# Turning the mixer's output-projection columns on the vector engine instead of the tensor engine

## The chip, the cores and the metric

The kernel runs on one core of a Trainium2 chip. The metric is the device time of one execution in microseconds, the median of several runs. Before the change it is 2063.3 us (three runs, 2062.99 to 2064.85).

## The reference

One block of a perceiver-like model on x of 2 x 128 tokens x 1024 channels, all in float32: x plus a cross attention over 2 x 2048 context rows, then x plus a state-space mixer, then x plus a mixture of experts. The change is in the mixer alone:

```python
proj = input_states @ in_proj_w.T              # gate 4096, x 4096, B and C 128 each, dt 64
hBC = silu(causal conv of width 4 + bias)      # x, B, C
y   = scan over the 128 positions (64 heads of 64) + D * x
yg  = y * silu(gate)
yn  = norm_w * (yg * rsqrt(mean(yg * yg) + eps))
out = yn @ out_proj_w.T                        # out_proj_w is 1024 x 4096
```

## The kernel before

Each float32 matmul operand is split in a high part (fp32r) and a low part (the rest), and each product is made of three matmuls. ACT writes the high part, DVE or POOL subtracts it to get the low part. A weight matrix lies in memory with the contracted index along the row, so each tile of it has to be turned before it is split.

The mixer (`mixer_block`) runs 32 steps; step i handles 128 of the 4096 inner channels (two heads). Its operands are three weight tiles of 128 x 1024: rows of `in_proj` for x, rows for the gate, and the columns `out_proj[:, 128 i : 128 i + 128]`. The first two are loaded in four pieces, turned on DVE in blocks of 32 x 32 (`turn_x` L1282, `turn_gate` L1289) into `m.wt`, made high on ACT (`high_x` L1222, `high_gate` L1228) and low on DVE (`split_x` L1294) and on POOL (`split_gate` L1191). The columns are loaded by one DMA (`load_cols`, L1168) in runs of 512 bytes, turned on PE in two halves of four 128 x 128 transposes into the PSUM bank SBK (`turn_cols`, L1389), and each half is made high on ACT (`high_cols`, L1232) and low on DVE (`split_cols`, L1300), both reading PSUM. SBK is also the bank of the scan matmuls (`scan`, L1405 and L1406), which ACT reads with `exp` (L1245).

No scheduler orders the work: every engine has a hand-written list per step, and runs it in that order, waiting on semaphores. In step i:

- PE: transposes of x (L1398), `scan`, `project_x(i+1)`, first half of `turn_cols(i)`, `project_gate(i)`, second half, `mix_heads(i)` (L1414), `sum_products(i-1)` (12 matmuls through `accumulate`). Matmuls of the projections and of `sum_products` have the helper's lines L70 to L72.
- DVE: products with dt (`xdt`, L1319), `turn_gate(i+1)`, `turn_x(i+2)`, `convolve(i+1)` (three taps, L1308), `split_cols(i, 0)`, `make_x(i+1)` (L1313), `split_x(i+2)`, the gate's product `sg` (L1334), `YV` (L1336), `YG` (L1340), `split_cols(i, 1)`, `yn_lo` (L1343).
- ACT: `exp` (L1245), `high_gate(i+1)`, `high_x(i+2)`, `first_tap(i+1)` (L1236), `high_cols(i, 0)`, `tanh_of_x(i+1)` (L1241), the gate's tanh (L1256), `high_cols(i, 1)`, the square (L1261), `yn_hi` (L1264).
- POOL: `weigh(i)` (L1198, waits for `exp`), `split_gate(i+1)`, `scan_weights(i+1)` (two products, atri_hi and atri_lo, L1186), `add_squares(i)` (L1205, waits for the square).
- SP: the DMAs `load_gate(i+3)`, `load_x(i+4)` (L943, four each), `load_cols(i+2)`. They wait until the buffer they fill has been turned.

Of the kernel before, what the change touches and what calls it, by code (L numbers as in the profile page):

```python
# [14 lines left out]
ALU = mybir.AluOpType  # L15
ACT = mybir.ActivationFunctionType
AX = mybir.AxisListType
F32 = mybir.dt.float32
# [3 lines left out]
P = 128  # L22
BATCH, SEQ, DM = 2, 128, 1024
KD = DM // P
# [14 lines left out]
Q = 32  # L39
# [1089 lines left out]
def mixer_block(nc, sem, in_proj, out_proj, t, m):  # L1129
# [17 lines left out]
    def by_batch(ap):  # L1147
        return ap.rearrange("p (b s) -> p b s", b=BATCH)

    with nc.Block() as block:  # L1150
        @block.sync
        def _(sp):
            def load_x(i):
                if i < STEPS:
                    sp.wait_ge(turned_x, i - 1)
                    mixer_load_rows(sp, m, in_proj, i, 0, i % 2)

            def load_gate(i):
                if i < STEPS:
                    sp.wait_ge(turned_gate, i - 1)  # L1160
                    mixer_load_rows(sp, m, in_proj, i, 1, i % 2)

            def load_cols(i):
                if i < STEPS:
                    if i >= 2:
                        sp.wait_ge(cols_turned, 2 * i - 2)
                    src = out_proj.rearrange("(h p) i -> p h i", p=P)[:, :, i * P:(i + 1) * P]
                    sp.dma_start(m.nat_c[:, i % 2, :].rearrange("p (h i) -> p h i", h=KD), src).then_inc(cols_loaded[i % 2], 16)  # L1168

            load_cols(0)  # L1170
            load_x(2)
            load_gate(2)
            load_cols(1)
            load_x(3)
            for i in range(STEPS):
                load_gate(i + 3)
                load_x(i + 4)
                load_cols(i + 2)

        @block.gpsimd  # L1180
        def _(pool):
            def scan_weights(i):
                tri = bc(bc(t.tri[:, :].rearrange("p (x y l) -> p x y l", x=1, y=1), 1, BATCH), 2, 2)
                for dst, src in ((m.atri_hi, m.a_hi[:, :, :].bitcast(F32)), (m.atri_lo, m.a_lo[:, :, :])):
                    col = bc(src[:, :, 2 * i:2 * i + 2].rearrange("p b (j l) -> p b j l", l=1), 3, SEQ)
                    ins = pool.tensor_tensor(dst[:, :].rearrange("p (b j l) -> p b j l", b=BATCH, j=2), tri, col, ALU.mult)  # L1186
                ins.then_inc(atri_ready, 1)

            def split_gate(i):
                pool.wait_ge(hi_gate, i + 1)  # L1190
                pool.tensor_tensor(m.w_lo[:, i % 2, 1, :], m.wt[:, 1, :], m.w_hi[:, i % 2, 1, :].bitcast(F32),  # L1191
                                   ALU.subtract).then_inc(lo_gate, 1)

            def weigh(i):
                pool.wait_ge(exp_done, i + 1)
                ev = m.e[:, :].rearrange("p (b j l) -> p b j l", b=BATCH, j=2)
                gm = bc(m.gm[:, :, :].rearrange("p b (x l) -> p b x l", x=1), 2, 2)
                pool.tensor_tensor(m.mt[:, :].rearrange("p (b j l) -> p b j l", b=BATCH, j=2), ev, gm,  # L1198
                                   ALU.mult).then_inc(m_ready, 1)

            def add_squares(i):
                pool.wait_ge(squared, i + 1)
                if i:
                    pool.wait_ge(sq_added, i)
                pool.tensor_tensor(m.sumsq[:, :], m.sumsq[:, :], m.sq[:, :], ALU.add).then_inc(sq_added, 1)  # L1205

            scan_weights(0)
            split_gate(0)
            for i in range(STEPS):
                weigh(i)  # L1210
                if i + 1 < STEPS:
                    split_gate(i + 1)
                    scan_weights(i + 1)
                add_squares(i)

        @block.scalar
        def _(act):
            def high_x(i):
                act.wait_ge(turned_x, i + 1)
                if i >= 2:  # L1220
                    act.wait_ge(x_filled, i - 1)
                act.activation(m.w_hi[:, i % 2, 0, :], m.wt[:, 0, :], ACT.Copy).then_inc(hi_x, 1)  # L1222
# [4 lines left out]
                    act.wait_ge(gate_filled, i - 1)  # L1227
                act.activation(m.w_hi[:, i % 2, 1, :], m.wt[:, 1, :], ACT.Copy).then_inc(hi_gate, 1)  # L1228

            def high_cols(i, half):  # L1230
                act.wait_ge(cols_turned, 2 * i + half + 1)
                act.activation(m.w_hi[:, i % 2, 2, half * HALF:(half + 1) * HALF], SBK[:, :], ACT.Copy).then_inc(hi_cols, 1)  # L1232

            def first_tap(i):
                act.wait_ge(x_filled, i + 1)
# [7 lines left out]
            def step(i):  # L1243
                act.wait_ge(s_filled, i + 1)
                act.activation(m.e[:, :], SBK[:, :], ACT.Exp).then_inc(exp_done, 1)  # L1245
                if i + 1 < STEPS:
                    high_gate(i + 1)
                if i + 2 < STEPS:
                    high_x(i + 2)
                if i + 1 < STEPS:  # L1250
                    first_tap(i + 1)
                high_cols(i, 0)
                if i + 1 < STEPS:
                    tanh_of_x(i + 1)
                act.wait_ge(gate_filled, i + 1)
                act.activation(m.thg[:, :], GBK[:, 0:TOK], ACT.Tanh, scale=0.5).then_inc(tanh_g, 1)  # L1256
                high_cols(i, 1)
                act.wait_ge(yg_ready, i + 1)
                if i:
                    act.wait_ge(sq_added, i)  # L1260
                act.activation(m.sq[:, :], YG, ACT.Square).then_inc(squared, 1)  # L1261
                if i >= 2:
                    act.wait_ge(mixed, i - 1)
                act.activation(m.yn_hi[:, i % 2, :], YG, ACT.Copy, scale=m.normw[:, i:i + 1]).then_inc(yn_hi, 1)  # L1264

            high_x(0)
            high_gate(0)
            first_tap(0)
# [8 lines left out]
        def _(dve):  # L1277
# [16 lines left out]
                dve.tensor_tensor(m.w_lo[:, i % 2, 0, :], m.wt[:, 0, :], m.w_hi[:, i % 2, 0, :].bitcast(F32),  # L1294
                                  ALU.subtract).then_inc(lo_x, 1)

            def split_cols(i, half):
                at = (slice(None), i % 2, 2, slice(half * HALF, (half + 1) * HALF))
                dve.wait_ge(hi_cols, 2 * i + half + 1)
                dve.tensor_tensor(m.w_lo[at], SBK[:, :], m.w_hi[at].bitcast(F32), ALU.subtract).then_inc(lo_cols, 1)  # L1300

            def convolve(i):
                dve.wait_ge(tapped, i + 1)
# [11 lines left out]
            def step(i):  # L1315
# [9 lines left out]
                    turn_x(i + 2)  # L1325
                if i + 1 < STEPS:
                    convolve(i + 1)
                split_cols(i, 0)
                if i + 1 < STEPS:
                    make_x(i + 1)  # L1330
                if i + 2 < STEPS:
                    split_x(i + 2)
                dve.wait_ge(tanh_g, i + 1)
                dve.scalar_tensor_tensor(m.sg[:, :], m.thg[:, :], 1.0, GBK[:, 0:TOK], ALU.add, ALU.mult).then_inc(sg_ready, 1)  # L1334
                dve.wait_ge(y_filled, i + 1)
# [2 lines left out]
                dve.wait_ge(y_ready, i + 1)  # L1338
                dve.wait_ge(sg_ready, i + 1)
                dve.tensor_tensor(YG, YV, m.sg[:, :], ALU.mult).then_inc(yg_ready, 1)  # L1340
                split_cols(i, 1)
                dve.wait_ge(yn_hi, i + 1)
                dve.scalar_tensor_tensor(m.yn_lo[:, i % 2, :], YG, m.normw[:, i:i + 1], m.yn_hi[:, i % 2, :].bitcast(F32),  # L1343
                                         ALU.mult, ALU.subtract).then_inc(yn_lo, 1)
# [24 lines left out]
        def _(pe):  # L1369
# [9 lines left out]
                    pe.wait_ge(yn_lo, i)  # L1379
                project(pe, t, m, GBK[:, 0:TOK], 1, i % 2).then_inc(gate_filled, 1)  # L1380

            def turn_cols(i, half):
                if half:
                    pe.wait_ge(lo_cols, 2 * i + 1)
                else:
                    pe.wait_ge(cols_loaded[i % 2], 16 * (i // 2 + 1))
                    pe.wait_ge(exp_done, i + 1)
                for r in range(4):
                    mm = pe.transpose(SBK[:, r * P:(r + 1) * P], m.nat_c[:, i % 2, (4 * half + r) * P:(4 * half + r + 1) * P],  # L1389
                                      t.ident[:, :])  # L1390
                mm.then_inc(cols_turned, 1)

            def turn_x(i):
                pe.wait_ge(xs_ready, i + 1)
                if i:
# [5 lines left out]
            def scan(i):  # L1401
                pe.wait_ge(atri_ready, i + 1)
                if i:
                    pe.wait_ge(lo_cols, 2 * i)
                pe.matmul(SBK[:, :], t.after[:, :], m.atri_hi[:, :], start=True, stop=False)  # L1405
                pe.matmul(SBK[:, :], t.after[:, :], m.atri_lo[:, :], start=False, stop=True).then_inc(s_filled, 1)  # L1406

# [8 lines left out]
                mm.then_inc(y_filled, 1)  # L1416

            def sum_products(i):
                pe.wait_ge(lo_cols, 2 * i + 2)
                pe.wait_ge(yn_lo, i + 1)  # L1420
                accumulate(pe, t, m, m.yn_hi[:, i % 2, :], m.yn_lo[:, i % 2, :], i % 2, i == STEPS - 1).then_inc(mixed, 1)

# [2 lines left out]
            for i in range(STEPS):  # L1425
                turn_x(i)
                scan(i)
                if i + 1 < STEPS:
                    project_x(i + 1)
                turn_cols(i, 0)  # L1430
                project_gate(i)
                turn_cols(i, 1)
                mix_heads(i)
                if i:
                    sum_products(i - 1)
# [424 lines left out]
def program(nc, x, ctx_1024, mask, Wq, Wk, Wv, Wo, in_proj_w, conv_w, conv_b, A_log, dt_bias, D, norm_w,  # L1860
            out_proj_w, gate_w, w1, w2, shared_w1, shared_w2, out):
    with ExitStack() as whole:
# [95 lines left out]
        with ExitStack() as stack:  # L1958
# [4 lines left out]
            m.nat = sb("nat", [P, 2, 2, DM])  # L1963
            m.nat_c = sb("nat_c", [P, 2, DM])
            m.wt = sb("wt", [P, 2, DM])
            m.w_hi = sb("w_hi", [P, 2, 3, DM], F32R)
            m.w_lo = sb("w_lo", [P, 2, 3, DM], F32R)
            m.vec_rows = sb("vec_rows", [XB + 2, 6 * P])
# [116 lines left out]
```

## Time and profile before

| | |
|---|---|
| median of the runs | 2063.3 us |
| profiled execution: device time | 2062.8 us |
| profiled execution: span of the page | 2061.1 us |
| busy share of the span | PE 95%, PEld 84%, DVE 67%, ACT 43%, POOL 42% |
| mixer's 32 steps | about 832 to 1190 us from the span's start |
| one full step | 11.12 us |

The page gives busy shares over the whole span; the mixer has its own balance, so the time is read from its stretch. A row of the timeline gives the start in us, the duration, the engine, the line, the operation and its tiles, and in brackets how long the engine stood idle before and whom it waited for. Successive operations of an engine overlap by some hundredths of a microsecond, so steps are measured from start to start.

### The profile page before, as it was taken

How to read it: one execution, taken by the hardware profiler on the slowest of the kernel's cores; microseconds unless marked ns; L12 is line 12 of the kernel's file. 1: busy time of each engine (PE TensorE's matmuls, PEld its weight loads, DVE VectorE, ACT ScalarE, POOL GpSimd, SP SyncE). 2: the span in 40 equal slices, each digit the busy share in tenths (PEclk: the TensorE clock that was granted, in tenths of full speed). 3: DMA queues.
4: the chain of work that ended last, by engine and by line, in shares of the span. 5: the costliest groups of instructions: out<-in, count | busy, mean ns of one | idle time of the engine just before them, and what ended most of it. 6: DMA issues, size and time to landing. Idle time of an engine off the chain costs nothing. (4 is left out here: it accounts for less than half of the span.)

```text
span 2061.1 us, 32231 instructions
## 1 busy us (share of the span) xinstructions
PE 1955.2 (95%) x11848; PEld 1734.0 (84%) x11848; DVE 1373.0 (67%) x2433; ACT 894.3 (43%) x1367; POOL 874.2 (42%) x444
## 2 busy tenths in 40 slices
PE   7999999799999985899999969999999999999998
PEld 6989989688988974899999948888888888888887
DVE  5353443345354355778778658888888888888886
ACT  5343443334344343455555434444444444444443
POOL 0011121011111201455655516666666666666664
PEclk9999999899999996999999969999999999999999
DMA  7311111221111113555555279999999999999990
GB/s 219 98 31 42 37 36 52 62 60 43 42 37 33 36 31 96 140 143 142 144 140 148 62 133 213 225 185 190 191 194 186 190 181 201 188 197 188 190 190 21
DMA packets 335194, 254.36 MB, mean 123 GB/s; under 512 B 52245, under 2 KB 325719, under 8 KB 335033
## 3 DMA queue, kind: packets, MB, share of 16 engines
q1 hardware_dynamic: 335032, 252.25, 58.6%
q8 instruction: 97, 1.59, 0.4%
q14 instruction: 65, 0.52, 0.1%
HBM read 251.14 MB, written 1.05 MB: 122 GB/s over the span
## 5 line engine op out<-in xcount | busy, mean ns | idle before, releaser
L1708 POOL TENSOR_TENSOR f_w_lo<-f_wt,f_w_hi 128x1024 fp32r<-128x1024 f32 x198 | 542.9, 2742 | 302.7 <-ACT f_w_hi L1725 302.3
L900 PE MATMUL bank<-t_xn_both,f_w_hi 128*128 128x512 f32 x1584 | 557.9, 393 | 2.0 <-DVE f_w_lo L1775 1.7
L901 PE MATMUL bank<-t_xn_both,f_w_lo 128*128 128x256 f32 x1584 | 447.6, 283 | 0.0
L900 PEld LDWEIGHTS bank<-t_xn_both,f_w_hi 128*128 128x128 f32 x1584 | 298.5, 188 | 67.9 <-DVE f_w_lo L1775 2.4
L1725 ACT ACTIVATE f_w_hi<-f_wt 128x1024 fp32r<-128x1024 f32 x297 | 301.7, 1046 | 4.6 <-DVE f_wt L1761 3.0
L901 PEld LDWEIGHTS bank<-t_xn_both,f_w_lo 128*128 128x128 f32 x1584 | 300.3, 190 | 3.7
L1761 DVE STREAM_TRANSPOSE f_wt<-f_nat 128x512 f32<-128x512 f32 x396 | 255.1, 683 | 9.0 <-PEq L1461 9.0
L328 POOL TENSOR_TENSOR a_w_lo<-a_w_nat,a_w_hi 128x1024 fp32r<-128x1024 f32 x31 | 74.9, 2417 | 250.8 <-ACT a_w_hi L375 250.8
L1730 ACT ACTIVATE bank<-f_gate 128x256 f32<-128x256 f32 x99 | 38.4, 388 | 312.6 <-DVE f_gate L1780 312.6
L70 PE MATMUL bank<-t_xn_both,m_w_hi 128*128 128x256 f32 (+1 forms) x536 | 154.4, 288 | 1.6 <-DVE m_w_lo L1294 1.6
L71 PE MATMUL bank<-f_w_lo,f_a_hi 128*128 128x512 f32 x396 | 154.6, 390 | 0.0
L72 PE MATMUL bank<-f_w_hi,f_a_lo 128*128 128x512 f32 x396 | 154.4, 390 | 0.0
L70 PE MATMUL bank<-f_w_hi,f_a_hi 128*128 128x512 f32 x396 | 154.3, 390 | 0.0
L71 PE MATMUL bank<-t_xn_both,m_w_hi 128*128 128x256 f32 (+1 forms) x536 | 151.2, 282 | 0.0
L72 PE MATMUL bank<-t_xn_both,m_w_lo 128*128 128x256 f32 (+1 forms) x536 | 151.2, 282 | 0.0
L1780 DVE TENSOR_REDUCE f_gate<-bank 128x256 f32<-128x512 f32 x99 | 68.4, 691 | 122.3 <-PE bank L901 117.3
L70 PE MATMUL bank<-a_wv_hi,a_ctx_hi 128*128 128x256 f32 x512 | 145.0, 283 | 0.3 <-DVE a_v_lo L547 0.3
L72 PE MATMUL bank<-a_wv_hi,a_ctx_lo 128*128 128x256 f32 x512 | 145.0, 283 | 0.0
L71 PE MATMUL bank<-a_wv_lo,a_ctx_hi 128*128 128x256 f32 x512 | 144.9, 283 | 0.0
L316 POOL TENSOR_TENSOR a_wk_lo<-a_kv_nat,a_wk_hi 128x512 fp32r<-128x512 f32 x16 | 21.1, 1317 | 278.2 <-ACT a_wk_hi L359 277.9
L542 DVE TENSOR_TENSOR a_k_lo<-bank,a_k_hi 128x512 fp32r<-128x512 f32 x64 | 44.3, 692 | 122.3 <-ACT a_k_hi L399 122.3
L1770 DVE STREAM_TRANSPOSE f_wt<-f_nat_c 128x1024 f32<-128x1024 f32 x99 | 122.2, 1234 | 0.0
(290 smaller groups left out, 4668.1 us busy)
## 6 DMA issues: line engine op xcount, KB each, us to landing
f_nat<-in_L_ffn_w SPq DMA_DIRECT2D x352, 256.0 KB, 7.1
m_nat<-in_L_attn_in_proj_w SPq DMA_DIRECT2D x256, 128.0 KB, 3.0
f_nat_c<-in_L_ffn_w SPq DMA_DIRECT2D x64, 512.0 KB, 11.6
a_w_nat<-in_L_xattn_Wo SPq DMA_DIRECT2D x32, 512.0 KB, 3.5
m_nat_c<-in_L_attn_out_proj_w SPq DMA_DIRECT2D x32, 512.0 KB, 4.2
f_nat_c<-in_L_ffn_w SPq DMA_DIRECT2D x32, 384.0 KB, 8.4
f_nat<-in_L_ffn_shared_w SPq DMA_DIRECT2D x44, 256.0 KB, 9.9
a_p<-in_L_xattn_Wq SPq DMA_DIRECT2D x16, 512.0 KB, 6.2
```

The lines of the kernel that those rows point to most:

```text
L70: pe.matmul(out, sh, mh, start=first and i == 0, stop=False)
L71: pe.matmul(out, sh, ml, start=False, stop=False)
L72: mm = pe.matmul(out, sl, mh, start=False, stop=last and i == n - 1)
L328: pool.tensor_tensor(wo_split(u, False), a.w_nat[:, :], wo_split(u, True).bitcast(F32), ALU.subtract).then_inc(wo_lo, 1)
L542: dve.tensor_tensor(a.k_lo[:, at], k_bank(h, c)[:, :], a.k_hi[:, at].bitcast(F32), ALU.subtract).then_inc(k_lo, 1)
L900: pe.matmul(bank[:, :], f.w_hi[:, s, w, at], t.xn_both[:, k, :, :].rearrange("p v s -> p (v s)"), start=k == 0, stop=False)
L901: mm = pe.matmul(bank[:, 0:TOK], f.w_lo[:, s, w, at], t.xn_hi[:, k, :], start=False, stop=k == KD - 1)
L1708: pool.tensor_tensor(f.w_lo[:, at.par, w, :], f.wt[:, at.par, w, :], f.w_hi[:, at.par, w, :].bitcast(F32), ALU.subtract).then_inc(lo_done, 1)
L1725: act.activation(f.w_hi[:, at.par, w, :], f.wt[:, at.par, w, :], ACT.Copy).then_inc(hi_done, 1)
L1761: ins = dve.transpose(to[:, 2 * e:2 * e + 2], f.nat[:, at.slot, n:n + 2, :].rearrange("p c (k h) -> p c k h", k=KD))
L1770: dve.transpose(f.wt[:, at.par, 2, :].rearrange("p (b h) -> p b h", h=Q), f.nat_c[:, at.chunk, :, jj * Q:(jj + 1) * Q]).then_inc(cols_turn ...
L1780: dve.tensor_reduce(to, bank[:, :].rearrange("p (v s) -> p s v", v=2), AX.X, ALU.add).then_inc(added, 1)
```

## The change

The columns are loaded in four pieces by quarter of the inner channels: piece a holds channels 32 a to 32 a + 31 of the step in partitions 32 a to 32 a + 31, as 32 runs of 32 values (128 bytes) per partition. SP issues pieces 0, 2 and 1, ACT issues piece 3 at the end of its step. DVE turns the whole tile by one 32 x 32-block transpose into a new SBUF tile `wt_c`, ACT makes all of it high with one activation, and POOL makes it low. PE's transposes are gone, and with them both halves of `high_cols` and `split_cols`; `scan(i)` waits for `exp` of the step before instead of the last `split_cols`.

```diff
+    def load_col_quad(eng, i, a):
+        src = out_proj.rearrange("(b p) i -> p b i", p=Q)[:, :, i * P + a * Q:i * P + (a + 1) * Q]
+        to = m.nat_c[a * Q:(a + 1) * Q, i % 2, :].rearrange("p (b i) -> p b i", i=Q)
+        eng.dma_start(to, src).then_inc(cols_loaded[i % 2], 16)
@@ SP
-                        sp.wait_ge(cols_turned, 2 * i - 2)
-                    src = out_proj.rearrange("(h p) i -> p h i", p=P)[:, :, i * P:(i + 1) * P]
-                    sp.dma_start(m.nat_c[:, i % 2, :].rearrange("p (h i) -> p h i", h=KD), src).then_inc(cols_loaded[i % 2], 16)
+                        sp.wait_ge(cols_turned, i - 1)
+                    for a in (0, 2, 1):
+                        load_col_quad(sp, i, a)
@@ POOL
+            def split_cols(i):
+                pool.wait_ge(hi_cols, i + 1)
+                pool.tensor_tensor(m.w_lo[:, i % 2, 2, :], m.wt_c[:, :], m.w_hi[:, i % 2, 2, :].bitcast(F32),
+                                   ALU.subtract).then_inc(lo_cols, 1)
...
                 add_squares(i)
+                split_cols(i)
@@ ACT
+            def high_cols(i):
+                act.wait_ge(cols_turned, i + 1)
+                if i >= 2:
+                    act.wait_ge(mixed, i - 1)
+                act.activation(m.w_hi[:, i % 2, 2, :], m.wt_c[:, :], ACT.Copy).then_inc(hi_cols, 1)
+            def load_last_quad(i):
+                if i < STEPS:
+                    if i >= 2:
+                        act.wait_ge(cols_turned, i - 1)
+                    load_col_quad(act, i, 3)
...
-                high_cols(i, 0)
                 if i + 1 < STEPS:
                     tanh_of_x(i + 1)
                 act.wait_ge(gate_filled, i + 1)
                 act.activation(m.thg[:, :], GBK[:, 0:TOK], ACT.Tanh, scale=0.5).then_inc(tanh_g, 1)
-                high_cols(i, 1)
+                high_cols(i)
...
                 act.activation(m.yn_hi[:, i % 2, :], YG, ACT.Copy, scale=m.normw[:, i:i + 1]).then_inc(yn_hi, 1)
+                load_last_quad(i + 2)
@@ DVE
+            def turn_cols(i):
+                if i:
+                    dve.wait_ge(lo_cols, i)
+                dve.wait_ge(cols_loaded[i % 2], 64 * (i // 2 + 1))
+                dve.transpose(m.wt_c[:, :].rearrange("p (b h) -> p b h", h=Q),
+                              m.nat_c[:, i % 2, :].rearrange("p (b i) -> p b i", i=Q)).then_inc(cols_turned, 1)
...
                     convolve(i + 1)
-                split_cols(i, 0)
                 if i + 1 < STEPS:
                     make_x(i + 1)
                 if i + 2 < STEPS:
                     split_x(i + 2)
+                turn_cols(i)
                 dve.wait_ge(tanh_g, i + 1)
...
                 dve.tensor_tensor(YG, YV, m.sg[:, :], ALU.mult).then_inc(yg_ready, 1)
-                split_cols(i, 1)
                 dve.wait_ge(yn_hi, i + 1)
@@ PE
                 if i:
-                    pe.wait_ge(lo_cols, 2 * i)
+                    pe.wait_ge(exp_done, i)
...
-                turn_cols(i, 0)
                 project_gate(i)
-                turn_cols(i, 1)
                 mix_heads(i)
```

## Rows read from the trace of the kernel before

**Rows 1.** Stretches: us, busy time (instructions) of each engine, PEclk, DMA share, GB/s

```profile
842.00:848.00 6.00, 4.68 (x37) 4.22 (x36) 4.90 (x9) 3.15 (x6) 2.75 (x3) 1.00 0.42 125
1000.00:1050.00 50.00, 49.84 (x368) 46.20 (x367) 39.20 (x66) 26.80 (x45) 29.55 (x23) 1.00 0.52 139
1008.00:1011.00 3.00, 3.00 (x16) 2.41 (x15) 2.74 (x6) 0.77 (x3) 0.74 (x1) 1.00 0.61 175
```

**Rows 2.** Timeline of PE around both groups of column transposes of one step

```profile
1003.17 0.28 PE L72 MATMUL bank<-t_xn_both,m_w_lo 128*128 128x256 f32 x1
...
1003.85 0.28 PE L71 MATMUL bank<-t_xn_both,m_w_hi 128*128 128x256 f32 x1
...
1006.30 0.28 PE L71 MATMUL bank<-t_xn_both,m_w_hi 128*128 128x256 f32 x1
1006.42 0.28 PE L72 MATMUL bank<-t_xn_both,m_w_lo 128*128 128x256 f32 x1
...
1007.23 0.39 PE L1414 MATMUL bank<-m_mt,m_xdt 128*128 128x128 f32 x2
```

**Rows 3.** Timeline of DVE, the same step and the start of the next

```profile
1000.22 0.49 DVE L1319 TENSOR_TENSOR m_xdt<-bank,m_dth 128x128 f32<-128x128 f32 x2 [0.31 <-PE bank L1398]
1000.63 1.23 DVE L1289 STREAM_TRANSPOSE m_wt<-m_nat 128x1024 f32<-128x1024 f32 x1
1001.78 1.20 DVE L1282 STREAM_TRANSPOSE m_wt<-m_nat 128x1024 f32<-128x1024 f32 x1
1004.57 1.51 DVE L1308 SCALAR_TENSOR_TENSOR m_z<-bank,m_convw,m_z 128x254 f32<-128x254 f32 x3 [1.58 <-ACT m_z L1236]
1006.00 0.68 DVE L1300 TENSOR_TENSOR m_w_lo<-bank,m_w_hi 128x512 fp32r<-128x512 f32 x1
1006.60 0.41 DVE L1313 SCALAR_TENSOR_TENSOR m_xs<-bank,m_z 128x256 f32<-128x256 f32 x1
1006.93 1.60 DVE L1294 TENSOR_TENSOR m_w_lo<-m_wt,m_w_hi 128x1024 fp32r<-128x1024 f32 x1
1008.45 0.41 DVE L1334 SCALAR_TENSOR_TENSOR m_sg<-m_thg,bank 128x256 f32<-128x256 f32 x1
...
1009.63 0.68 DVE L1300 TENSOR_TENSOR m_w_lo<-bank,m_w_hi 128x512 fp32r<-128x512 f32 x1
1010.53 0.48 DVE L1343 SCALAR_TENSOR_TENSOR m_yn_lo<-bank,m_normw,m_yn_hi 128x256 fp32r<-128x256 f32 x1 [0.23 <-ACT m_yn_hi L1264]
1011.34 0.49 DVE L1319 TENSOR_TENSOR m_xdt<-bank,m_dth 128x128 f32<-128x128 f32 x2 [0.32 <-PE bank L1398]
```

**Rows 4.** Timeline of ACT, the same step

```profile
1001.89 1.06 ACT L1228 ACTIVATE m_w_hi<-m_wt 128x1024 fp32r<-128x1024 f32 x1 [0.61 <-DVE m_wt L1289]
...
1006.11 0.39 ACT L1241 ACTIVATE bank<-m_z 128x256 f32<-128x256 f32 x1 [1.09 <-DVE m_z L1308]
...
1009.75 0.39 ACT L1261 ACTIVATE m_sq<-bank 128x256 f32<-128x256 f32 x1 [1.73 <-DVE bank L1340]
```

**Rows 5.** Timeline of POOL, the same step

```profile
1001.36 1.31 POOL L1198 TENSOR_TENSOR m_mt<-m_e,m_gm 128x512 f32<-128x512 f32 x1 [1.51 <-ACT m_e L1245]
1003.03 2.40 POOL L1191 TENSOR_TENSOR m_w_lo<-m_wt,m_w_hi 128x1024 fp32r<-128x1024 f32 x1 [0.37 <-ACT m_w_hi L1228]
1005.40 1.04 POOL L1186 TENSOR_TENSOR m_atri_hi<-t_tri,m_a_hi 128x512 fp32r<-128x512 f32 x1
1006.40 1.04 POOL L1186 TENSOR_TENSOR m_atri_lo<-t_tri,m_a_lo 128x512 fp32r<-128x512 f32 x1
1010.22 0.74 POOL L1205 TENSOR_TENSOR m_sumsq<-m_sumsq,m_sq 128x256 f32<-128x256 f32 x1 [2.78 <-ACT m_sq L1261]
```

**Rows 6.** One line each, whole span: duration ns min/median/max, first and last start

```profile
L1770 DVE STREAM_TRANSPOSE f_wt<-f_nat_c x99: 1200/1234/1239, 1232.5 to 2042.7; 128x1024 f32<-128x1024 f32 x99
L1294 DVE TENSOR_TENSOR m_w_lo<-m_wt,m_w_hi x32: 1215/1593/1608, 820.2 to 1162.7; 128x1024 fp32r<-128x1024 f32 x32
L1168 SPq DMA_DIRECT2D m_nat_c<-in_L_attn_out_proj_w x32: 384/384/437, 817.8 to 1163.2; - x32
```

More of the change, by code:

```diff
@@ L1228, in high_gate @@
                 act.activation(m.w_hi[:, i % 2, 1, :], m.wt[:, 1, :], ACT.Copy).then_inc(hi_gate, 1)
-            def high_cols(i, half):
-                act.wait_ge(cols_turned, 2 * i + half + 1)
-                act.activation(m.w_hi[:, i % 2, 2, half * HALF:(half + 1) * HALF], SBK[:, :], ACT.Copy).then_inc(hi_cols, 1)
+            def high_cols(i):
[8 more added lines that the diff above has]
+                    load_col_quad(act, i, 3)
             def first_tap(i):
@@ L1264, in step @@
                 act.activation(m.yn_hi[:, i % 2, :], YG, ACT.Copy, scale=m.normw[:, i:i + 1]).then_inc(yn_hi, 1)
+                load_last_quad(i + 2)
+            load_last_quad(0)
+            load_last_quad(1)
             high_x(0)
@@ L1295, in split_x @@
                                   ALU.subtract).then_inc(lo_x, 1)
[L1297 to L1300, printed above, removed]
+            def turn_cols(i):
[4 more added lines that the diff above has]
+                              m.nat_c[:, i % 2, :].rearrange("p (b i) -> p b i", i=Q)).then_inc(cols_turned, 1)
             def convolve(i):
@@ L1380, in project_gate @@
                 project(pe, t, m, GBK[:, 0:TOK], 1, i % 2).then_inc(gate_filled, 1)
[L1382 to L1391, printed above, removed]
             def turn_x(i):
@@ L1418, in sum_products @@
             def sum_products(i):
-                pe.wait_ge(lo_cols, 2 * i + 2)
+                pe.wait_ge(lo_cols, i + 1)
                 pe.wait_ge(yn_lo, i + 1)
@@ L1965, in program @@
             m.wt = sb("wt", [P, 2, DM])
+            m.wt_c = sb("wt_c", [P, DM])
             m.w_hi = sb("w_hi", [P, 2, 3, DM], F32R)
```

## The prediction

> **What bounds the kernel now.** I read the stretches first, because a busy share over the whole span says nothing of the mixer. In a stretch of full mixer steps PE is busy 49.84 of 50 us and DVE 39.20, with the clock at 1.00 [rows 1]. One step lasts 11.12 us (1011.34 - 1000.22, xdt to xdt) [rows 3]. So PE is the bound, and work taken off PE looks like time won. The second question is how far behind PE the next round of waits is. DVE's timeline answers it: a busy share of 78% hides that DVE cannot use its idle time. Before the convolution it stands idle 1.58 us for ACT, before yn_lo 0.23 us for ACT, and only 0.32 us at the start of a step is spent waiting for PE [rows 3]. ACT in turn waits for DVE before high_gate (0.61 us), before the tanh of x (1.09 us) and before the square (1.73 us) [rows 4]. DVE and ACT thus form a closed round, xdt to the next xdt, in which PE takes part only by that 0.32 us. Without it the round is 11.12 - 0.32 = 10.80 us long; it is only 3% shorter than PE's.
>
> **What PE gives up.** The first group of transposes lies between the L72 matmul at 1003.17 and the L71 matmul at 1003.85, which without it would be two matmul slots (0.12 us each, 1006.30 to 1006.42) apart: 0.68 - 0.23 = 0.45 us. The second lies between 1006.42 and 1007.23: 0.81 - 0.12 = 0.69 us, with the wait for split_cols in it [rows 2]. PE's own round falls by 1.14 us to 9.98 us. If nothing else were in the way that would be 30 x 1.14 = 34 us. (30 of the 32 steps have the full lists of DVE and ACT; I count the last two, which lose and win parts of the lists, at nothing in sum, with 2 us to either side.)
>
> **What DVE and ACT get.** I build the new round from xdt = 0, start to start.
> - Up to the convolution nothing changes: xdt, turn_gate, turn_x, and ACT's high_gate, high_x and first_tap give 4.35 us (1004.57 - 1000.22) [rows 3], and the tanh of x starts at 5.89 (1006.11 - 1000.22) [rows 4]. PE comes earlier than before, but this stretch is set by ACT behind turn_gate.
> - The first split_cols goes. It started at 1006.00 and kept DVE 0.60 us, but it lay beside the tanh [rows 3, 4]: make_x needs that, so it starts at 5.89 + 0.39 + 0.05 for the signal = 6.33 instead of 6.38. Gain 0.05 us, not 0.60.
> - split_x at 6.33 + 0.33 = 6.66. It took 1.52 us start to start (1006.93 to 1008.45), of it 0.38 us a delay; more below.
> - turn_cols is new here, ahead of sg. Nearest rows: the 128 x 1024 transposes of the same form, 1.23 us long, 1.15 start to start (1000.63 to 1001.78) [rows 3], and 1200 to 1239 ns in the third stage [rows 6]. I take 1.15; with its signal at worst 1.24. Its waits cost nothing: the piece was asked for two steps earlier, and lo_cols of the step before comes at about 2.4 of this step (below), turn_cols at 8.
> - sg, YV and YG follow unchanged, 1.30 us to the square (1008.45 to 1009.75) [rows 3, 4], then 0.78 to yn_lo (1009.75 to 1010.53). The second split_cols (1009.63) lay in the shadow of that trip over ACT, so it gives back nothing. The next xdt follows yn_lo after 0.40 (0.48 long, less the 0.08 by which 1.23 us ops overlap) [rows 3].
>
> With split_x at 1.52: 6.66 + 1.52 + 1.15 + 1.30 + 0.78 + 0.40 = 11.81 us. PE needs 9.98 and waits; yg, which releases its next transposes, comes at about 10.5.
>
> **ACT's other parts.** high_cols is one activation of 1024 columns, 1.06 us as the one at 1001.89 [rows 4]. It starts when turn_cols is done, 8.07 + 1.26 = 9.3, and ends at 10.4, just before the square at about 10.5: hidden by 0.1 us; each 0.1 us by which it is later is 0.1 us more per step. ACT's DMA issue follows yn_hi at about 11.2. SP's issue of the columns took 0.384 us [rows 6], and ACT has until exp (0.6 us) must be done ahead of the next high_gate, 11.7 + 1.67: it can lose 1.4 us for nothing. SP issues three pieces for one, 0.8 us more per step, on a queue that waits most of the step.
>
> **POOL.** It adds split_cols, 2.40 us as split_gate's [rows 5], after add_squares. The square at 10.5 puts add_squares at 10.99 (0.47 behind, 1010.22 - 1009.75) and split_cols 0.71 later at 11.70, the start of the next step, until 2.37. weigh then runs 2.37 to 3.65 (before: 1.14), needed by mix_heads only at about 5; split_gate to 6.02, atri_hi 6.02 to 7.06, atri_lo behind it. POOL is busy 8.9 of 11.7 us; it is no bound.
>
> **The meeting of split_x and POOL.** split_x has a minimum of 1215 ns and a median of 1593 [rows 6]. In the step shown it starts at 1006.93 while POOL runs atri_lo until 1007.44, 0.51 us of overlap, and takes 0.38 us longer; that product alone ran undisturbed [rows 3, 5]. In the new round split_x (6.66) meets atri_hi (until 7.06), 0.40 us of overlap, so a delay of 0.27 by the same rule, if POOL lets DVE in between its two products. The round is then 11.81 - 0.11 = 11.70 us. Bounds: no meeting at all, 11.43; DVE kept out until both products are done (8.07), a delay of 1.28, 12.71. I take 11.70, since the one row of such a meeting shows DVE waiting for the rest of a single product.
>
> The Trainium skill ("SBUF — State Buffer", the section on two separate sides) says that DVE with two SBUF inputs and GpSimd take a shared pair of ports as an exclusive lock, the one that starts first for its whole instruction. By it DVE waits for atri_hi alone and the sum stays at 11.70; the trace agrees as far as one product goes (0.38 us), and no row shows two in a row. The skill's page "DMA: Bandwidth & Descriptors" (Specifications) wants runs of at least 512 bytes for line rate, which speaks against the runs of 128 bytes here; it gives no price for them.
>
> **DMA.** Per step the engines now give 0.52 x 11.12 = 5.8 us, and the 512 KB of columns take 0.61 x 3 = 1.83 of that [rows 1]. The same bytes come in four times as many packets. If a small packet costs a quarter, nothing changes; if it costs as much as one of 512 bytes, 7.3 us replace 1.83, 11.3 us per step, which just fits in 11.7. So I cost it at nothing, and the cover is the longer step.
>
> **Sum.** (11.70 - 11.12) x 30 = 17.4 us on the profiled 2062.8, 2080.2; the median lies 0.5 above, so 2080.7, rounded to 2081.
>
> **Rivals.**
> 1. DVE is kept out for both products: 12.71 us, +1.59 x 30 = +48, 2111. For: POOL issues the two back to back (1006.40 is 1.00 behind 1005.40 [rows 5]). Against: the single product's row.
> 2. Small packets cost more than the old ones, say a quarter more: 4.0 + 9.1 = 13.1 us per step, +60, 2123. Against: it needs more than four times the DMA time for the same bytes.
> 3. The other side: PE stays the bound. Its place is the round of DVE and ACT: only if that gets under 9.98 us, 1.7 less than I sum, does PE's saving arrive in full, -34, 2029; under 11.12 it begins to be faster. The 1.58 us idle before the convolution would have to vanish, or turn_cols to sit in it. For: it is the usual result of relieving an engine that is busy to 99.7%. Against: turn_cols stands behind split_x, and the first split_cols was hidden.
> 4. No change: some 0.58 us of the waits shrink with the phases (a signal quicker, split_x undisturbed, 0.27), 2063.
> A drop of the clock by PE's new idle time is possible, but a stretch with PE busy 4.68 of 6 us still shows 1.00 [rows 1], and here it would be 10 of 11.7; I give it nothing.
>
> **Numbers.** Forecast, with split_x's meeting anywhere from none (2072) to now, or a few tenths more from high_cols (up to 2092): 0.58. Rival 1 0.15, rival 2 0.06, rival 3 and anything short of it 0.14, rival 4 0.07. Within 0.2% (4 us, about what a measurement can tell here) lie 2059 to 2067. Slower is 0.58 + 0.15 + 0.06 = 0.79. The range of 8 in 10 takes the forecast, rival 1 and most of rival 4: 2064 to 2114. Forecast's own range: 2072 to 2092.
>
> **What would show it.** Right: steps of 11.7 us; PE idle some 1.7 us per step ahead of L1398, waiting for DVE's YG; DVE still idle some 1.6 us ahead of the convolution and no longer waiting for PE at xdt; split_x at about 1.5 us; weigh waiting for no one. Rival 1: split_x at 2.5 us. Rival 2: turn_cols or turn_gate behind a DMA. Wrong: PE still without gaps and steps near 10 us.

## The result and the profile after

The changed kernel takes 2082.86 us (four runs, 2081.49 to 2084.32), the kernel before 2063.14 us beside it. The ratio is 1.0097 with a 95% interval of 1.0079 to 1.0114: 19.7 us slower. The forecast was 2081. The profiled execution of the changed kernel has a span of 2080.2 us, 19.1 more than before.

The mixer's balance has turned over. The stretch view of the changed kernel, with the columns of [rows 1]:

```profile
842.00:848.00 6.00, 6.00 (x30) 5.81 (x30) 3.16 (x5) 2.99 (x5) 6.00 (x4) 0.55 0.77 162
1000.00:1050.00 50.00, 44.16 (x311) 39.93 (x310) 37.68 (x61) 23.38 (x38) 42.32 (x27) 1.00 0.65 137
```

The first stretch lies in the mixer's second step, which is taken up below. In the 50 us of the second PE is busy 44.16 us instead of 49.84 [rows 1], DVE a little less than before too, POOL 42.32 instead of 29.55. No engine is full, and still the steps are longer. That is what a closed round of waits looks like: each engine of the round waits for the other in turn, and none is full. DVE's timeline of one step shows it:

```profile
1006.61 0.48 DVE L1342 TENSOR_TENSOR m_xdt<-bank,m_dth 128x128 f32<-128x128 f32 x2
1007.01 1.23 DVE L1310 STREAM_TRANSPOSE m_wt<-m_nat 128x1024 f32<-128x1024 f32 x1
1008.17 1.20 DVE L1303 STREAM_TRANSPOSE m_wt<-m_nat 128x1024 f32<-128x1024 f32 x1
1010.95 1.51 DVE L1331 SCALAR_TENSOR_TENSOR m_z<-bank,m_convw,m_z 128x254 f32<-128x254 f32 x3 [1.58 <-ACT m_z L1255]
1012.91 0.42 DVE L1336 SCALAR_TENSOR_TENSOR m_xs<-bank,m_z 128x256 f32<-128x256 f32 x1 [0.46 <-ACT bank L1260]
1013.25 1.43 DVE L1315 TENSOR_TENSOR m_w_lo<-m_wt,m_w_hi 128x1024 fp32r<-128x1024 f32 x1
1014.61 1.23 DVE L1322 STREAM_TRANSPOSE m_wt_c<-m_nat_c 128x1024 f32<-128x1024 f32 x1
1015.77 0.38 DVE L1357 SCALAR_TENSOR_TENSOR m_sg<-m_thg,bank 128x256 f32<-128x256 f32 x1
...
1017.84 0.48 DVE L1365 SCALAR_TENSOR_TENSOR m_yn_lo<-bank,m_normw,m_yn_hi 128x256 fp32r<-128x256 f32 x1 [0.82 <-ACT m_yn_hi L1282]
1018.24 0.48 DVE L1342 TENSOR_TENSOR m_xdt<-bank,m_dth 128x128 f32<-128x128 f32 x2
```

The step is 18.24 - 6.61 = 11.63 us, against 11.12 [rows 3]. xdt now follows yn_lo at once; the 0.32 us spent waiting for PE are gone. The 1.58 us ahead of the convolution are where they were. Where split_cols used to fill time, DVE now waits for ACT: 0.46 us ahead of make_x, 0.82 instead of 0.23 us ahead of yn_lo. So both split_cols are gone, and gave back nearly nothing.

ACT, same step:

```profile
1015.88 1.06 ACT L1245 ACTIVATE m_w_hi<-m_wt_c 128x1024 fp32r<-128x1024 f32 x1 [2.70 <-DVE m_wt_c L1322]
1017.05 0.39 ACT L1279 ACTIVATE m_sq<-bank 128x256 f32<-128x256 f32 x1
1017.06 0.32 ACTq L1153 DMA_DIRECT2D m_nat_c<-in_L_attn_out_proj_w  x1
1017.33 0.47 ACT L1282 ACTIVATE m_yn_hi<-bank,m_normw 128x256 fp32r<-128x256 f32 x1
1018.08 0.60 ACT L1264 ACTIVATE m_e<-bank 128x512 f32<-128x512 f32 x1 [0.28 <-PE bank L1417]
```

high_cols ends at 1016.94, 0.11 us ahead of the square, and the DMA issue runs on ACT's queue beside the square and yn_hi, in nobody's way.

POOL, same step:

```profile
1012.57 1.04 POOL L1191 TENSOR_TENSOR m_atri_hi<-t_tri,m_a_hi 128x512 fp32r<-128x512 f32 x1
1013.57 2.02 POOL L1191 TENSOR_TENSOR m_atri_lo<-t_tri,m_a_lo 128x512 fp32r<-128x512 f32 x1
1017.51 0.73 POOL L1210 TENSOR_TENSOR m_sumsq<-m_sumsq,m_sq 128x256 f32<-128x256 f32 x1 [1.92 <-ACT m_sq L1279]
1018.20 2.42 POOL L1214 TENSOR_TENSOR m_w_lo<-m_wt_c,m_w_hi 128x1024 fp32r<-128x1024 f32 x1
1020.59 1.29 POOL L1203 TENSOR_TENSOR m_mt<-m_e,m_gm 128x512 f32<-128x512 f32 x1
```

split_x starts at 1013.25 with atri_hi running to 1013.61 and is 0.21 us longer than its 1.22. Then it is POOL's atri_lo that pays: 2.02 us instead of 1.04 [rows 5]. DVE was let in between the two products.

The waits from 845 to 1180 us, summed, four of the rows (who waited for whom, us in all, times, longest):

```profile
ACT m_w_hi L1245 <- DVE m_wt_c L1322: 77.4, 29, 2.7
...
DVE m_z L1331 <- ACT m_z L1255: 47.4, 29, 3.1
...
PE bank L1409 <- DVE bank L1363: 40.9, 28, 1.5
...
DVE m_yn_lo L1365 <- ACT m_yn_hi L1282: 22.9, 28, 0.8
```

The first row is `high_cols`, which waits for turn_cols. L1409 is PE's transpose of x, which needs the bank that DVE reads for YG (L1363): PE now waits there about 1.5 us in each step, and no wait of DVE for PE is left.

The whole difference of the two profiles, by stretches from row to row of DVE:

| stretch | before | after | difference |
|---|---|---|---|
| start to the mixer's first xdt | 832.61 | 829.82 | -2.8 |
| first xdt to m_var (the end of the sums) | 357.34 | 373.22 | +15.9 |
| m_var to the first expert step | 45.80 | 46.94 | +1.1 |
| first to last of the 99 expert steps | 811.41 | 816.34 | +4.9 |
| rest | 13.94 | 13.88 | -0.1 |
| span | 2061.1 | 2080.2 | +19.1 |

The first row scatters: in all profiles of this case it lies between 829.8 and 833.3. The others are taken up below.

### The profile page after: what moved, and what is told of

It reads as the page before. It is cut to its first block and busy times, and to the rows that moved or that the text cites. A ratio compares the mean times of both kernels' runs of the same rounds, so it can differ in the third digit from the quotient of the medians.

```text
span 2080.2 us, 31812 instructions
## 1 busy us (share of the span) xinstructions
PE 1929.4 (93%) x11592; PEld 1706.0 (82%) x11592; DVE 1366.2 (66%) x2401; ACT 891.0 (43%) x1335; POOL 974.1 (47%) x476
```

## The experiments

Every edit stands against the changed kernel unless it says otherwise. "Steps" are the distances between successive xdt in the middle of the mixer.

**1. turn_cols in DVE's idle time.**

```diff
                 if i + 2 < STEPS:
                     turn_x(i + 2)
+                turn_cols(i)
                 if i + 1 < STEPS:
                     convolve(i + 1)
...
                     split_x(i + 2)
-                turn_cols(i)
```

> The changed kernel with turn_cols moved on DVE from behind split_x to behind turn_x, where DVE stands idle 1.58 us for ACT. Theory (the closed round of DVE and ACT sets the step, 11.63 us in the changed kernel): turn_cols ends at 3.9 of the step, before ACT's first tap lets the convolution start at 4.35, so the round loses its 1.16 us: 10.47 us per step, about 35 us less than the changed kernel and 19 less than before: 2044. Rival (DVE's total work or POOL is what costs, or turn_cols waits there for POOL's split_cols of the step before): the step stays above 11 us, 2065 or more.

2048.23 us (four runs, 2046.51 to 2050.49), ratio to the kernel before 0.9938 (0.9921 to 0.9954); steps 10.49 us. DVE's timeline:

```profile
1002.72 1.20 DVE L1322 STREAM_TRANSPOSE m_wt_c<-m_nat_c 128x1024 f32<-128x1024 f32 x1
1004.38 1.51 DVE L1331 SCALAR_TENSOR_TENSOR m_z<-bank,m_convw,m_z 128x254 f32<-128x254 f32 x3 [0.46 <-ACT m_z L1255]
```

The convolution still starts 4.34 us behind xdt (1000.04); its idle time fell from 1.58 to 0.46 us. The same transpose, with the same total work on DVE, costs 1.13 us per step more in one place than in the other, which is its whole length of 1.16 but for 0.03. The steps are as expected; the time is 4 us above, of which 2.5 us lie in the expert steps (813.9 us).

**2. Long runs, one DMA of SP.**

```diff
-                    for a in (0, 2, 1):
-                        load_col_quad(sp, i, a)
+                    src = out_proj.rearrange("(h p) i -> p h i", p=P)[:, :, i * P:(i + 1) * P]
+                    sp.dma_start(m.nat_c[:, i % 2, :].rearrange("p (h i) -> p h i", h=KD), src).then_inc(cols_loaded[i % 2], 16)
...
-                dve.wait_ge(cols_loaded[i % 2], 64 * (i // 2 + 1))
+                dve.wait_ge(cols_loaded[i % 2], 16 * (i // 2 + 1))
...
-                load_last_quad(i + 2)
...
-            load_last_quad(0)
-            load_last_quad(1)
```

> The changed kernel with the columns loaded as before by one DMA of SP in runs of 512 bytes, no DMA by ACT; the tile then holds the weights in another order, so the mixer's sum is not the reference's. Theory: the short runs and ACT's issue cost nothing, the step stays at 11.63 us and the time within 3 us of 2083. Rival (the short runs or the issue on ACT's queue are part of the 0.5 us per step): 5 to 15 us less.

2083.09 us (one run), steps 11.62 us. The stretch view:

```profile
1000.00:1050.00 50.00, 44.20 (x312) 39.97 (x310) 37.69 (x61) 23.37 (x38) 42.33 (x27) 1.00 0.51 137
```

The DMA share is 0.51 instead of 0.65 at the same 137 GB/s and nothing else moves. The short runs have a price, 0.14 x 11.62 = 1.6 us of all 16 engines per step, but it is hidden. The edit takes the issue off ACT's queue as well, and both together cost the step nothing.

**3. scan_weights ahead of split_gate on POOL.**

```diff
-                    split_gate(i + 1)
                     scan_weights(i + 1)
+                    split_gate(i + 1)
```

> The changed kernel with scan_weights ahead of split_gate on POOL. split_x then meets split_gate (about 5.6 to 8.0 of the step) at 6.64. Theory (DVE waits for the rest of the single POOL instruction that it meets): split_x is delayed by about 1.36 - 0.13 = 1.2 us instead of 0.2, the step is 12.6 us, the time 2113. Rival (the longer split_x is a matter of shared bandwidth, in proportion to the overlap): split_x takes at most 0.9 us longer than its 1.22 and the step grows by less than 0.6 us, 2100 or less.

2110.05 us (one run), steps 12.6 us. POOL's split_gate and DVE's split_x:

```profile
1000.39 2.39 POOL L1196 TENSOR_TENSOR m_w_lo<-m_wt,m_w_hi 128x1024 fp32r<-128x1024 f32 x1
```

```profile
1001.44 2.43 DVE L1315 TENSOR_TENSOR m_w_lo<-m_wt,m_w_hi 128x1024 fp32r<-128x1024 f32 x1
```

split_gate runs to 1002.78, 1.34 us into split_x, which is 2.43 - 1.22 = 1.21 us longer, while POOL's own instruction keeps its 2.39. That is a wait for the end of the other's instruction, not shared bandwidth: the one that came second pays nearly the whole overlap.

**4. The kernel before with fewer PE transposes** (against the kernel before).

```diff
-                for r in range(4):
+                for r in range(1):
                     mm = pe.transpose(SBK[:, r * P:(r + 1) * P], m.nat_c[:, i % 2, (4 * half + r) * P:(4 * half + r + 1) * P],
```

> The kernel before with one of four PE transposes in each half of turn_cols, so most columns are not turned and the mixer's sum is not the reference's. PE's round falls by about 0.65 us, nothing else changes. Theory (a round of DVE and ACT of 10.80 us stands right behind PE): only 0.32 us per step arrives, the step is 10.8 us and the time 2053. Rival (PE alone is the bound): 0.65 x 30 = 20 us, 2043.

2051.43 us (one run), steps 10.80 us. DVE at a step's end:

```profile
1005.31 0.48 DVE L1343 SCALAR_TENSOR_TENSOR m_yn_lo<-bank,m_normw,m_yn_hi 128x256 fp32r<-128x256 f32 x1 [0.23 <-ACT m_yn_hi L1264]
1005.78 0.49 DVE L1319 TENSOR_TENSOR m_xdt<-bank,m_dth 128x128 f32<-128x128 f32 x2
```

Nothing but PE was relieved, and 0.32 us per step arrived, exactly the wait of xdt for PE [rows 3]. The second round stood at 10.80 us before the change was made.

**5. Both: turn_cols in the gap and split_x behind YG** (against experiment 1).

```diff
-                if i + 2 < STEPS:
-                    split_x(i + 2)
                 dve.wait_ge(tanh_g, i + 1)
...
                 dve.tensor_tensor(YG, YV, m.sg[:, :], ALU.mult).then_inc(yg_ready, 1)
+                if i + 2 < STEPS:
+                    split_x(i + 2)
                 dve.wait_ge(yn_hi, i + 1)
```

> turn_cols behind turn_x on DVE as in the first experiment, and split_x moved from ahead of sg to behind YG, where DVE stands idle 0.82 us for ACT's square and yn_hi. Theory: the round of DVE and ACT then is 10.49 - 1.35 + about 0.4 (what of split_x the idle time does not cover) = 9.5 us, under PE's own 9.98, so PE is the bound again: steps of 10.0 us, 15 us less than the first experiment: 2033. Rival (POOL, busy 8.8 us per step and locked out about 1.0 us while split_x runs, becomes the bound, or split_x waits there for a whole POOL instruction): steps of 10.3 us or more, 2042 or more.

2031.46 us (four runs, 2029.07 to 2034.0), ratio to the kernel before 0.9857 (0.9839 to 0.9875); steps 9.97 us. The stretch, and DVE's timeline:

```profile
1000.00:1050.00 50.00, 50.00 (x362) 46.62 (x361) 42.34 (x71) 27.87 (x45) 46.26 (x31) 1.00 0.85 161
```

```profile
1008.66 1.22 DVE L1315 TENSOR_TENSOR m_w_lo<-m_wt,m_w_hi 128x1024 fp32r<-128x1024 f32 x1
1009.79 0.48 DVE L1365 SCALAR_TENSOR_TENSOR m_yn_lo<-bank,m_normw,m_yn_hi 128x256 fp32r<-128x256 f32 x1
1010.78 0.49 DVE L1342 TENSOR_TENSOR m_xdt<-bank,m_dth 128x128 f32<-128x128 f32 x2 [0.51 <-PE bank L1409]
```

PE is full again, and DVE waits 0.51 us for it. split_x now covers the trip over ACT, and no POOL instruction is running when it starts (it takes 1.22 us, its minimum); POOL pays, add_squares grows from 0.74 to 1.23 us. This is the fastest kernel of all, 29 us under the one before: the step falls to PE's own 9.98 us, as in rival 3 of the prediction, once the other round is brought under it. The mixer is 35.3 us shorter than before; the expert steps take 5.1 us of that back and the stretch ahead of them 1.1.

**6 to 8. Where the expert steps lose 3 to 5 us.** The code of that stage is the same in all kernels. Its loop body runs twice. At the turn DVE and then PE stand still. Changed kernel, DVE and PE:

```profile
1691.34 0.69 DVE L1789 TENSOR_REDUCE f_gate<-bank 128x256 f32<-128x512 f32 x1 [5.29 <-issue]
```

```profile
1696.57 0.39 PE L900 MATMUL bank<-t_xn_both,f_w_hi 128*128 128x512 f32 x1 [3.81 <-DVE bank L1799]
```

The kernel before, DVE and PE:

```profile
1676.77 0.69 DVE L1780 TENSOR_REDUCE f_gate<-bank 128x256 f32<-128x512 f32 x1 [4.96 <-issue]
```

```profile
1678.88 0.49 PE L900 MATMUL bank<-t_xn_both,f_w_hi 128*128 128x512 f32 x1 [0.37 <-issue]
```

```profile
1680.81 0.43 DVE L1790 TENSOR_TENSOR bank<-bank,f_sgc 128x256 f32<-128x256 f32 x1
```

Before, PE idles 0.37 us, then come steps of 7.0, 7.0 and 7.8 us and the usual 8.3. In the changed kernel it idles 3.81 us, its matmuls then take 0.63 instead of 0.39 us for about 3 us (granted clock 0.50 from 1697.3 to 1700.4), and no step is shorter than 8.3. The profile puts these 3.81 us down to DVE's product L1799, but that can't be the wait: in the kernel before the same matmul starts at 1678.88, ahead of the same product (L1790 there) at 1680.81. So in the changed kernel PE too stands for nothing that the profile shows.

Three edits asked whose instructions count: one more wait per step on PE, two more waits in all on DVE (both on the changed kernel; the expectation speaks of a single one, so its exact question was not put), and one more wait per step on POOL (on the kernel before).

```diff
@@ PE, scan(i)
                 pe.wait_ge(atri_ready, i + 1)
+                pe.wait_ge(xs_ready, i + 1)
@@ DVE, ahead of the first split_x
+            dve.wait_ge(hi_x, 1)
+            dve.wait_ge(turned_x, 1)
             split_x(0)
@@ POOL of the kernel before, weigh(i)
+                pool.wait_ge(s_filled, i + 1)
                 pool.wait_ge(exp_done, i + 1)
```

> The changed kernel with one more wait per step on PE, on a semaphore that is long reached: 32 more PE instructions, nothing else. It asks where the expert stage's extra 4.9 us at the turn of its loop comes from. Theory 1 (where PE's instructions stand as they are fetched at the loop's turn): the 99 expert steps take 811 us again instead of 816, the time is 2078. Theory 2 (the phase of the engines or DVE's and ACT's own instructions): they stay at 814 to 817, the time 2083. The mixer's steps stay at 11.6 us in either.

> The changed kernel with a single further wait on DVE, on a semaphore long reached, ahead of the mixer's first split_x. The change leaves DVE with one instruction less in all than the kernel before, and at the turn of the expert stage's loop DVE stands still 5.3 us for its instructions (4.96 before). Theory 1 (what costs there is where DVE's instructions stand): the 99 expert steps take 811 us, the time is 2078. Theory 2 (not DVE's instructions): 814 to 817 us as before the edit, 2083.

> The kernel before with one more wait per step on POOL, long reached: 32 more POOL instructions, as many as the change adds there. Theory 1 (where POOL's instructions stand costs time at the turn of the expert stage's loop): the 99 expert steps take 814 to 817 us instead of 811, the time is 2066. Theory 2 (not POOL's instructions): 811 us and 2062. The mixer's steps stay at 11.12 us in either.

The 99 expert steps took 815.5 us (2081.51 in all), 816.4 us (2085.24) and 811.7 us (2060.95), one run each. None of the three took the stage from one length to the other. By kernel the stage takes 811.2 to 811.7 us where PE still turns the columns (three profiles), and 813.9 to 816.5 where DVE does (seven, all the other profiles of this case). How long DVE stands at the turn does not decide it: 5.8 us in experiment 8, with 0.7 us idle on PE and the short stage, against 4.9 us in experiment 6, with 2.9 us idle on PE and the long one. PE's idle time does go with it: 0 to 0.7 us in the three, 2.9 to 4.0 us in the seven. Experiment 6 moved PE's instructions by one per step only, while the kernels of the short stage have two (experiment 4) or eight transposes more per step on PE, with their waits. So the place of PE's instructions is not ruled out as the cause, and neither is any other part of the change; what sets this is open.

## Why the prediction was right

**The bound was read rightly.** The prediction said that a round of DVE and ACT of 10.80 us stands behind PE's 11.12. Experiment 4 gives 10.80.

**The new round, term by term.** Expected and measured, from xdt: convolution 4.35 and 4.34; make_x 6.33 and 6.30; split_x 6.66 and 6.64; its length start to start 1.41 and 1.36; turn_cols 1.15 and 1.16; sg to the square 1.30 and 1.28; square to yn_lo 0.78 and 0.79; yn_lo to xdt 0.40 and 0.40. Sum 11.70 and 11.63. The first split_cols was worth 0.08 us (0.05 expected), the second nothing. high_cols was expected to end 0.1 us ahead of the square and did.

**The meeting with POOL.** Delays were 0.38 us for 0.51 of overlap before [rows 3, 5], 0.21 for 0.36 after, 1.21 for 1.34 in experiment 3. The remainder of POOL's instruction less 0.13 to 0.15 us is the rule that the sum used. Between two products back to back DVE is let in, so rival 1 (12.71 us) is out. The Trainium skill's rule ("SBUF — State Buffer", the section on two separate sides), an exclusive lock for one instruction, says the same; the trace agrees in all three, and in POOL's atri_lo of 2.02 us, which waits for split_x in its turn.

**What was costed at nothing.** DMA and its issues: experiment 2, nothing on the time. The estimate had the price of the short runs open between nothing and 5.5 us per step; it was 1.6, within the cover. The clock at PE's new idle time: 1.00 in the steady stretch. Only the second step shows 0.55 in its stretch and lasts 12.96 us; in experiments 6 and 7, the changed kernel with nothing but a wait added, that step takes the usual 11.62 us, so this belongs to the one execution that was profiled and not to the change.

**Where the number was lucky.** Expected were 30 x 0.58 = 17.4 us, all of it in the mixer. Measured are +0.9 for the first step (12.79 against 11.87), +1.8 for the second (12.96 against 11.13), 28 x 0.495 = 13.9 for the next, -1.5 for step 30 (9.35 against 10.88) and +0.8 for the end (12.76 against 11.95, where the last sum waits for POOL's split_cols): 15.9 together. The term that was mis-sized is the step, 0.50 instead of 0.58 us. Two parts were not in the sum. One is 1.1 us between the mixer and the experts; the router's clock is lower there (0.51 on average in the 10 us that begin 10 us behind m_var, against 0.74 before), and just before, at the end of the mixer, PE idled 1.8 us for split_cols; that the one led to the other was not tested. The other is the 4.9 us of the expert stage. The start, 2.8 us shorter in this profile, hid about half of these 6.0 us. So the sum was 1.5 us too high in the mixer and had nothing for 6.0 us elsewhere: the mechanism was right, and that the total came within 2 us is in part luck.

**Rivals.** 1 is excluded above. 2 is excluded by experiment 2. 3 and 4 both asked for a shorter round of DVE and ACT; experiments 1 and 5 show that it can be had, by order alone, but the change as made did not have it.

## What to carry to other kernels

Before work is taken from the busiest engine, measure the next closed round of waits: the bound's slack is what the other engines wait for it per step (here 0.32 us), and no more than that can arrive. The engine that receives the work should do it where it waits for somebody, not where it is on that round; the same transpose was worth +0.5 us or -0.6 us per step by its place alone. And an instruction of VectorE with two inputs in SBUF should not be placed behind the start of a long GpSimd instruction that reads SBUF: it cost 1.21 us in experiment 3.

## What was not expected of the hardware

- The stage after the mixer, with unchanged code, takes 811 us in one family of kernels and 814 to 816 in the other. At its loop's turn DVE stands still for 4.8 to 5.8 us with nothing to wait for in the profile, and PE 0 to 0.7 us in the one family and 2.9 to 4.0 us in the other. The few waits added on PE, DVE or POOL in experiments 6 to 8 don't switch it.
- The same 512 KB in runs of 128 instead of 512 bytes took 1.6 us more of all DMA engines per step, about 3.4 instead of 1.8 (0.61 x 3 us [rows 1]): four times the packets cost less than twice the time.
